# Differential attention with a quantised FFN on eight cores: projection by matrix with V first, the first head from pieces, out-projection beside the last scores, FFN three tiles behind

**Profile.** One profiled execution on the slowest core, in us unless ns is written; L12 is line 12 of the kernel. 1 busy time (PEld: TensorE's weight loads), 2 busy tenths in 40 slices (PEclk: granted clock), 3 DMA queues, 4 the chain that ended last, 5 costly groups with the idle time before them and its releaser, 6 DMA issues.

```text
span 2585.3 us, 32551 instructions; the slowest of 8 cores (2473.3 to 2585.3 us)
## 1 busy us (share of the span) xinstructions
PE 2309.1 (89%) x10240; PEld 1014.7 (39%) x10240; DVE 1447.4 (56%) x2225; ACT 1243.2 (48%) x2274; POOL 63.1 (2%) x122
## 2 busy tenths in 40 slices
PE   5999979798989997979998988898987649999995
PEld 2444434343434443434443433343433214444442
DVE  0255646454646654646555554555655626777776
ACT  0155646465646665646655555555655811111111
POOL 0000000000000000000000000000000010000000
PEclk9889989899989999989998999898999979999998
DMA  9537494949494867686596859685777583444432
GB/s 159 86 68 122 83 108 80 102 78 118 78 112 85 129 86 111 89 99 108 92 95 90 99 95 90 93 101 89 118 137 145 104 267 82 132 107 104 116 96 66
DMA packets 687766, 272.67 MB, mean 105 GB/s; under 512 B 668400, under 2 KB 668400, under 8 KB 682736
## 3 DMA queue, kind: packets, MB, share of 16 engines
q1 hardware_dynamic: 670608, 201.38, 47.2%
q0 software_dynamic: 16992, 69.21, 17.6%
HBM read 148.91 MB, written 25.17 MB: 67 GB/s over the span
## 4 chain that ended last, share of the span: by engine, by line
PE 60%; DVE 12%; SPq 12%; DMA 9%; issue 3%; ACT 3%; DVEq 0%; POOL 0%; ACTq 0%; POOLq 0%
PE psP L187 35%; PE psS L206 13%; SPq L150 12%; PE psO L218 8%; DMA vv<-vt 3%; DMA dt<-p 3%; PE psS L399 2%; DVE p L291 2%; DMA xw<-xT 2%; ACT dump L441 2%; DMA oc<-osc 1%; PE psP L419 1%; DVE tf L530 1%; DVE xr L535 1%; DVE f L533 1%
## 5 line engine op out<-in xcount | busy, mean ns | idle before, releaser
L260 ACT ACTIVATE p<-psS 128x1024 bf16<-128x1024 f32 x1024 | 1047.6, 1026 | 800.5 <-PE psS L206 658.3
L187 PE MATMUL psP<-xw,wr 128*128 128x512 bf16 x5120 | 1315.1, 391 | 55.3 <-DVE vt L274 27.9
L187 PEld LDWEIGHTS psP<-xw,wr 128*128 128x128 bf16 x5120 | 511.6, 100 | 704.3 <-issue 175.8
L206 PE MATMUL psS<-qk 128*128 128x512 bf16 x2048 | 628.5, 389 | 137.4 <-ACT p L260 137.1
L291 DVE SCALAR_TENSOR_TENSOR p<-p,gg 128x2048 bf16<-128x2048 bf16 x256 | 602.0, 2352 | 27.0 <-DVE p L289 0.5
L206 PEld LDWEIGHTS psS<-qk 128*128 128x128 bf16 x2048 | 199.6, 99 | 404.6 <-issue 196.5
L218 PE MATMUL psO<-dt,vv 128*128 128x512 bf16 x1024 | 271.8, 390 | 36.0 <-DMA dt<-p 35.8
L274 DVE CAST qk<-psP 128x512 bf16<-128x512 f32 x256 | 175.7, 686 | 213.4 <-PE psP L187 213.1
L399 PE MATMUL psS<-xw,oc 128*128 128x512 bf16 x1024 | 228.5, 385 | 20.8 <-DMA oc<-osc 20.8
L282 DVE TENSOR_TENSOR ss<-acc 128x2 f32<-128x2 f32 x256 | 40.3, 157 | 364.3 <-ACT p L260 364.3
L441 ACT ACTIVATE dump<-xr 128x1024 bf16<-128x1024 f32 x64 | 67.6, 1057 | 351.4 <-DVE xr L535 261.8
(11 more groups left out here) (39 smaller groups left out, 467.4 us busy)
## 6 DMA issues: line engine op xcount, KB each, us to landing
wr<-wqkv POOLq DMA_DIRECT2D x80, 512.0 KB, 11.8
xr<-x SPq DMA_DIRECT2D x16, 1024.0 KB, 5.5
out<-xr SPq DMA_DIRECT2D x16, 1024.0 KB, 5.2
xw<-xT POOLq DMA_DIRECT2D x4, 2048.0 KB, 48.7
osc<-ot SPq DMA_DIRECT2D x64, 128.0 KB, 2.7
xw<-wo POOLq DMA_DIRECT2D x16, 512.0 KB, 9.5
oc<-osc SPq DMA_DIRECT2D x16, 512.0 KB, 7.0
wf<-wffn POOLq DMA_DIRECT2D x16, 512.0 KB, 15.0
```

The source lines that it names most:

```text
L187: mm = te.matmul(psP[:, (g % 2) * 512:(g % 2) * 512 + 512], wr[:, (i % WSLOTS) * 2048 + c * 128:(i % WSLOTS) * 2048 + (c + 1) * 128], xw[: ...
L206: mm = te.matmul(psS[k % 2][:, n * 512:(n + 1) * 512], q, qk[h % 2][:, k0:k0 + 512], start=True, stop=True)
L260: sc.activation(out, psS[k % 2][:], AF.Exp, scale=INV_SQRT_HD, accum_out=acc[:, (s % 4) * 4 + j:(s % 4) * 4 + j + 1]).then_inc(sEXP, 1)
```

**Timings so far.**

| | before |
|---|---|
| time, median of 3 | 2570.19 us (2567.63 to 2604.11) |
| profiled execution, span of the slowest core | 2585.3 us |
| spans of the 8 cores | 2473.3 to 2585.3 us |
| granted TensorE clock of the slowest core | 0.941 |
| TensorE matmul busy | 2309.1 us (89%), 10240 matmuls |
| VectorE / ScalarE busy | 1447.4 us (56%) / 1243.2 us (48%) |
| exponentials (128x1024) | 1024, 1026 ns each, and 197 ns each for reading the sum |
| DMA | 272.67 MB, mean 105 GB/s |

**Computes.**

```python
attn1 = softmax(q1 @ k1.T / sqrt(128)); attn2 = softmax(q2 @ k2.T / sqrt(128))
out = concat_heads((attn1 - lam[h] * attn2) @ v) @ o_w.T
x = layernorm(x + out)
q, scale = int8_per_token(x)                      # absmax / 127 per token
f = float16(float32(q @ weight.T) * scale * w_scale + bias)
x = layernorm(x + f)
```

**Modification.** The projection loops over the matrices outside and the token blocks inside, V first; V is transposed after step 4 of the head before its own, not after step 14. The weight loads are issued as each matrix ends. The first head accumulates five groups at once in eight banks from quarter pieces of x and of its weights. PV runs eight steps behind, not six. For the last head V comes last, inside that head's own steps 1, 2, 3 and 5, and two out-projection tiles run in eight more of its steps. wo is cast to bf16 in DRAM during the heads and read from there. The FFN runs three tiles behind the out-projection, its weights lie partly in xw and the slots, the last tile is handled in quarters, and osc is laid out by token tile, so that a tile is loaded in rows of 4 KB.

```diff
-PVLAG = 6
+PVLAG = 8
...
+V, Q1, K1, Q2, K2 = range(5)
+KINDS = [[V, Q1, K1, Q2, K2]] * (H - 1) + [[Q1, K1, Q2, K2, V]]
+PV_STEPS15 = (0, 4, 8, 12)
+V_STEPS15 = (1, 2, 3, 5)
+O_STEPS15 = (6, 7, 9, 10, 11, 13, 14, 15)
+O_ORDER = ([(q, c) for q in range(3) for c in range(15)] + [(q, 15) for q in range(3)]
+           + [(q, c) for q in range(3, 8) for c in range(16)])
...
+def matrix_end(i):
+
+    h, m = i // NM, i % NM
+    return (NB - 1) * NM + m + 1 if h == 0 else GPH * h + NB * (m + 1)
...
+            def group(g):
+
+                h, r = g // GPH, g % GPH
+                if h == 0:
+                    return 0, r % NM, r // NM, banks[(g + 4) % 8]
+                return h, r // NB, r % NB, psP[:, (g % 2) * 512:(g % 2) * 512 + 512]
...
-                wload(0)
-                xload(0)
-                for i in range(1, NM):
-                    wload(i)
-                for tb in range(1, NB):
-                    xload(tb)
+                def wcast(c):
+                    g.dma_start(out=wob_d[c], in_=wo_d[c]).then_inc(sWOB, 16)
+
+                wr0 = wr[:, 0:NM * 2048].rearrange("p (m f) -> p m f", m=NM)
+                for n in range(NB * NP):
+                    tb, p = n // NP, n % NP
+                    if n >= 2:
+                        g.wait_ge(sX[n - 2], 16)
+                    g.dma_start(out=xw[:, tb * 8192 + p * 2048:tb * 8192 + (p + 1) * 2048],
+                                in_=xt_d[tb][:, p * 2048:(p + 1) * 2048]).then_inc(sX[n], 16)
+                    if tb == 0:
+                        g.dma_start(out=wr0[:, :, p * 512:(p + 1) * 512],
+                                    in_=w0_d[p].rearrange("p (m f) -> p m f", m=NM)).then_inc(sW0[p], 16)
                 wload(5)
                 wload(6)
                 for i in range(WSLOTS, H * NM):
-                    old = i - WSLOTS
-                    g.wait_ge(sPJ, GPH * (old // NM) + (NB - 1) * NM + old % NM + 1)
-                    g.wait_ge(sW[i % WSLOTS], 16 * (i // WSLOTS))
+                    g.wait_ge(sPJ, matrix_end(i - WSLOTS))
                     wload(i)
+                    if i % 3 == 0 and 24 <= i < 24 + 3 * NC_:
+                        wcast(i // 3 - 8)
+                g.wait_ge(sWOB, 16 * NC_)
+                for c in range(6):
+                    g.wait_ge(sPJ, matrix_end(73 + c))
+                    g.dma_start(out=wo_sb(c), in_=wob_d[c]).then_inc(sWO[0], 16)
...
-                    sy.wait_ge(sEV, GPH * h + (NB - 1) * NM + 1)
+                    if h == 0:
+                        sy.wait_ge(sEV, (NB - 1) * NM + 1)
+                    elif h < H - 1:
+                        sy.wait_ge(sEV, GPH * h + NB)
+                    else:
+                        sy.wait_ge(sEV, GPH * H)
...
-                    if s % NT == NT - 2 and s // NT + 1 < H:
+                    if s % NT == 4 and s // NT + 1 < H - 1:
                         vtrans(s // NT + 1)
-                    if s % 4 == 3 and s >= PVLAG + 1:
-                        owrite((s - PVLAG - 1) // 4)
-                for b in range((NSTEP - PVLAG - 1) // 4 + 1, NB * H):
-                    owrite(b)
+                    if s == S15 + 4:
+                        vtrans(H - 1)
...
-                for u in range(GPH * NC_):
-                    proj(0, u)
-                for s in range(NSTEP):
+                def early_out(q, c):
+                    i, n = q // 4, q % 4
+                    if c == 0:
+                        if n == 0:
+                            te.wait_ge(sOCP[i], 16)
+                        if q == 0:
+                            te.wait_ge(sOE, BLK15)
+                        elif q < 3:
+                            te.wait_ge(sEV, GPH * H)
+                        else:
+                            te.wait_ge(sZ, q - 2)
+                    if q == 0 and c in (0, 6, 10, 14):
+                        w = (0, 6, 10, 14).index(c)
+                        te.wait_ge(sWO[w], (96, 64, 64, 32)[w])
+                    if c == NC_ - 1:
+                        te.wait_ge(sOE, BLK15 + 1)
+                    mm = te.matmul(
+                        (O1, P0, P1)[q % 3],
+                        ot[:, i * 128:(i + 1) * 128] if c == NC_ - 1 else oc[i % 2][:, c * 128:(c + 1) * 128],
+                        wo_sb(c)[:, n * 512:(n + 1) * 512],
+                        start=(c == 0), stop=(c == NC_ - 1))
+                    if c == NC_ - 1:
+                        mm.then_inc(sA, 1)
+
+                for tb in range(NB):
+                    for p in range(NP):
+                        te.wait_ge(sX[tb * NP + p], 16)
+                        if tb == 0:
+                            te.wait_ge(sW0[p], 16)
+                        for m in range(NM):
+                            for c in range(4 * p, 4 * p + 4):
+                                proj(tb * NM + m, c)
+                for s in range(S15):
                     h, qt = s // NT, s % NT
+                    per = 5 if h + 1 < H - 1 else 4
                     for j in range(4):
                         score(s, j)
-                        if h + 1 < H:
-                            for u in range(qt * 20 + j * 5, qt * 20 + j * 5 + 5):
-                                proj(h + 1, u)
+                        for u in range((qt * 4 + j) * per, (qt * 4 + j + 1) * per):
+                            proj(GPH * (h + 1) + u // NC_, u % NC_)
                         if s >= PVLAG and (s - PVLAG) % 4 == 0:
                             for kt in range(4 * j, 4 * j + 4):
                                 pv((s - PVLAG) // 4, kt)
-                for b in range((NSTEP - PVLAG - 1) // 4 + 1, NB * H):
-                    for kt in range(NT):
-                        pv(b, kt)
+                for qt in range(NT):
+                    s = S15 + qt
+                    for j in range(4):
+                        score(s, j)
+                        for r in range(4):
+                            if qt in PV_STEPS15:
+                                pv((s - PVLAG) // 4, 4 * j + r)
+                            elif qt in V_STEPS15:
+                                proj(LASTG + 16 + V_STEPS15.index(qt), 4 * j + r)
+                            else:
+                                q, c = O_ORDER[O_STEPS15.index(qt) * 16 + 4 * j + r]
+                                early_out(q, c)
...
-                        if j == 1 and s >= PVLAG + 1 and (s - PVLAG - 1) % 4 == 0:
+                        if j == 0 and s >= PVLAG + 1 and (s - PVLAG - 1) % 4 == 0:
...
-                for s in range(NSTEP):
+                for s in range(S15):
                     h, qt = s // NT, s % NT
+                    per = 20 if h + 1 < H - 1 else 16
                     if s >= 1:
                         combine(s - 1)
-                    if h + 1 < H:
-                        for grp in range(qt * 20 // NC_, (qt + 1) * 20 // NC_):
-                            evac(GPH * (h + 1) + grp)
-                combine(NSTEP - 1)
+                    for grp in range(qt * per // NC_, (qt + 1) * per // NC_):
+                        evac(GPH * (h + 1) + grp)
+                combine(S15 - 1)
+                for qt in range(1, 6):
+                    combine(S15 + qt - 1)
+                    if qt in V_STEPS15:
+                        evac(LASTG + 16 + V_STEPS15.index(qt))
...
+                pv(BLK15 + 2)
+                outproj(2)
+                pv(BLK15 + 3)
+                outproj(3)
+                for k in range(NT - 1):
+                    ffn(k)
+                    if k + 4 < NT:
+                        outproj(k + 4)
+                ffn_last()
...
+                for qt in range(6, NT):
+                    combine(S15 + qt - 1)
+                    for q in Q_DONE.get(qt, ()):
+                        add_x(q // 4, q % 4)
+                combine(NSTEP - 1)
+                quantise(0)
+                add_x(2, 0)
+                add_x(2, 1)
+                quantise(1)
+                add_x(3, 0)
+                add_x(3, 1)
+                quantise(2)
+                for k in range(NT):
+                    add_ffn(k)
+                    finish(k)
+                    if k + 3 < NT:
+                        quantise(k + 3)
+                    if k + 4 < NT:
+                        add_x(k + 4, 0)
+                        add_x(k + 4, 1)
```

More of the change, by code:

```diff
@@ L23 @@
 NM = 5
+NP = 4
 GPH = NB * NM
+LASTG = GPH * (H - 1)
 NSTEP = H * NT
+S15 = (H - 1) * NT
 WSLOTS = 7
-PVLAG = 6
+PVLAG = 8
+BLK15 = NB * (H - 1)
 INV_SQRT_HD = 1.0 / np.sqrt(128.0)
@@ L33, with pieces, pieces_before, squares_before @@
 INV127 = 1.0 / 127.0
+V, Q1, K1, Q2, K2 = range(5)
[5 more added lines that the diff above has]
+           + [(q, c) for q in range(3, 8) for c in range(16)])
+Q_DONE = {9: (0, 1, 2), 10: (3,), 11: (4,), 13: (5,), 14: (6,), 15: (7,)}
+WO_SLOTS = (3, 4, 5, 6, 0, 1)
+WF_SLOT = 2
+LN_ORDER = [(1, 0), (1, 1), (1, 2)]
+for _k in range(13):
+    LN_ORDER += [(2, _k), (1, _k + 3)]
+LN_ORDER += [(2, 13), (2, 14), (2, 15)]
```

(247 more changed lines are left out.)

279 lines of the change are left out of this document (135 added, 144 removed).

**Outcome.** Change in run time: -9.9%.

| | before | changed |
|---|---|---|
| time | 2567.63 to 2604.11 us | 2323.58 and 2331.95 us |
| profiled execution, span of the slowest core | 2585.3 us | 2322.0 us |
| spans of the 8 cores | 2473.3 to 2585.3 us | 2304.1 to 2322.0 us |
| granted TensorE clock of the 8 cores | 0.941 to 0.961 | 0.983 to 0.987 |
| TensorE matmul busy | 2309.1 us (89%) | 2229.1 us (96%) |

The ratio of the times is 0.9014, 95% interval 0.8906 to 0.9121: about 10% faster.

A forecast was written before the change was run, and what follows sets the result against it. TensorE was taken to bound the kernel, with 2,181 us of matmuls. Savings of 140 + 17 + 30 + 30 + 18 = 235 us, less some 10 given back, took 2,570 to 2,345 us, range 2,260 to 2,420.

The forecast's parts named there:

- heads: stalls and low clock at each head's end: At each head's end, two thirds of TensorE's 117 us wait, other waits and low clock go: about 140 us saved.
- first head from pieces: At the start TensorE waits 27.4 us for x; pieces let it start on a quarter: 17 us saved.
- work moved into the last head: V and out-projection matmuls fill TensorE's hole in the last head: 41 us less elsewhere, some 30 kept.
- boundary and tail together: Boundary idle time shrinks from 45 us to 15; FFN lag and quartered last tile save some 18 of 27 us.
- copy of wo, denser DMA: The extra copy of wo through memory and denser DMA give some 10 us of the gain back.
- PV lag: TensorE's wait for dt before the PV blocks, counted in the heads' sum: 20 us saved.
- The rival: Dense matmuls hold the clock at 0.81 over the whole kernel: 2,690 us; chance of slower 0.02.

**Why the prediction was right, and where its terms were off.**

The main cause of the gain is that the weight loads no longer come in a burst at each head's end. Before, the five loads of a head were issued within 22 us, because with the token blocks outside all five matrices come free together; the transpositions that empty ScalarE's buffers then took 24.4 us to land in place of 4.4, ScalarE waited, and TensorE behind it. With matrix-major order, spread loads and early V put alone into the kernel before, it took 2,395 us against 2,590. With the loads bunched again in the changed kernel it took 2,463 us against 2,324, with V transposed late again 2,319, and with both 2,520: the burst alone costs some 139 us, and a late V adds some 55 us to that, but nothing without a burst. The Trainium skill states (page "DMA: Bandwidth & Descriptors", section "Issuing engines are not separate DMA queues") that DMAs started by different engines run on the same 16 DMA engines and interleave. The traces agree: loads issued by GpSimd raised the landing of transpositions issued by the sync engine from 4.4 to 24.4 us.

| step of the prediction | foretold, us | measured, us |
|---|---|---|
| heads: stalls and low clock at each head's end | 140 | 195 |
| first head from pieces | 17 | 21, of which 11 from the pieces |
| work moved into the last head | 30 | 20 |
| boundary and tail together | 48 | 21 |
| copy of wo, denser DMA | -10 | not seen |
| time | 2,345 | 2,324 |

That the total is so near is partly luck: the heads gave 55 us more than foretold, the last head, the boundary and the tail 37 us less, and the 10 us given back were not to be seen. The two profiled executions close without a remainder, with 202 us for the heads (from the first score to the first score of the last head it took 219.4 us less, of which 17 are matmuls that moved to later stages): 21 + 202 + 20 + 21 is the 263 us between their spans. The 195 us are what that part measured alone.

*Heads, mis-sized.* The mechanism named was right (loads, V and the next head's work meet at each head's end). Of TensorE's 117 us behind ScalarE I took away two thirds, and with 27 us behind VectorE's casts, 20 us behind dt and 20 us of clock said about 140 (the parts add up to 145). Nearly all of the wait went, and the clock gave more: between 300 and 1700 us alone 132 us of idle time and 35 us of lower clock were won. The share of two thirds stood on nothing; the wait hung on one cause and went with it.

*PV lag, misplaced.* The 20 us are TensorE's wait for dt before the PV blocks, which I counted to the heads. Of its 35.8 us only 1.3 lie between 300 and 1900 us; 9.7 lie from 1900 us to the end of the last head but one, 14.2 in the last head and 10.6 behind it. With the lag of eight steps the changed kernel has none of it.

*Start, half of it luck.* Pieces of x were to take 17 us off the 27.4 that TensorE waits there. The first score starts at 90.3 us, not at 110.9, but the wait fell only to 16.7 us (now for pieces of the weights), so the pieces gave some 11 us. The other 10 are clock: core 3, the slowest in the profile before, ran at 0.81 from 60 to 180 us, and on the six cores that had 1.00 there the first score started at 100.5 to 102.8 us. What stays at the start confirms the main cause: at the end of head 0 all matrices still end together, five loads go out from 87.5 to 91.0 us, and the V transposition issued beside them is slow. From the chain of waits of the changed kernel (start, us, what):

```profile
87.87 24.66 DMA vv<-vt
```

TensorE idles for 12.9 us for it.

*Last head, mis-sized.* It was to take 41 us of work, V's last projection and two out-projection tiles, from elsewhere into ScalarE's shadow, and to keep 30 of them. (The 41 us that its own scores and PV blocks cost TensorE are right: the trace has eight score matmuls a step, 2,048 in 256 steps, and not the 16 that the section on the kernel before names.) From its first score to its last it took 89.3 us before (1982.1 to 2071.4) and takes 110.8 now (1742.1 to 1852.9), so 41 - 21.5 = 19.5 us are kept. The reason is the same mechanism, made anew: GpSimd's timeline of the changed kernel there shows

```profile
1753.19 2.27 POOL L479 DMA_DIRECT2D xw<-wob  x4 [8.61 <-PE psP L277]
1758.47 2.62 POOL L479 DMA_DIRECT2D xw<-wob  x4 [3.02 <-PE psP L277]
1763.97 1.07 POOL L479 DMA_DIRECT2D xw<-wob  x2 [2.88 <-PE psP L277]
1765.13 1.05 POOL L482 DMA_DIRECT2D xr<-x  x2
1766.18 1.07 POOL L476 DMA_DIRECT2D xw<-wffn  x2
```

fourteen loads in 14 us, and the windows of the changed kernel around them (us, busy (x instructions) of PE, PEld, DVE, ACT, POOL; clock, DMA share, GB/s):

```profile
1743.00:1765.00 22.00, 21.72 (x102) 9.70 (x101) 16.71 (x28) 17.77 (x33) 7.39 (x13) 1.00 1.04 235
1765.00:1783.00 18.00, 1.22 (x6) 0.42 (x5) 2.90 (x2) 1.46 (x3) 2.16 (x5) 0.61 1.04 278
1783.00:1853.00 70.00, 62.69 (x272) 27.17 (x271) 43.49 (x70) 51.23 (x94) 3.20 (x6) 0.93 1.01 175
```

For 18 us every engine stands nearly still: ScalarE waits 17.8 us for dt, and TensorE 16.8 us for ScalarE. No run undid this burst alone, so its price is argued from these rows. That a burst does this in the last head is shown: in the kernel before with the heads' part put in, the sixteen loads of wo went out within 20 us in place of fours 30 to 35 us apart, and TensorE waited 31.5 us there.

*Boundary and tail, mis-sized.* From the last score to the end it took 513.9 us before and 469.1 now. Of these 44.8 us, 27.3 are the two out-projection tiles that moved into the last head (128 matmuls of 0.213 us), and one PV block of 16 matmuls (3.4 us) came in, so 21 us are left of the 48 foretold. TensorE's waits there, in the kernel before:

```profile
PE psS L399 <- DMA oc<-osc: 20.8, 2, 13.3
PE psP L419 <- DMA qT<-qb: 12.8, 1, 12.8
PE psO L218 <- DMA dt<-p: 10.6, 1, 10.6
```

and in the changed kernel:

```profile
PE psS L617 <- DVE xr L766: 9.8, 1, 9.8
PE psP L637 <- DVE tf L804: 7.9, 1, 7.9
PE psO L597 <- ACT ot L668: 5.7, 1, 5.7
```

The waits for oc, qT and dt are gone, but others on VectorE and ScalarE took their place: 23.4 us in all where there were 44.2. Windows show the two terms apart (columns as above). The boundary, first in the kernel before and then in the changed one:

```profile
2060.00:2140.00 80.00, 44.60 (x172) 17.76 (x172) 24.12 (x39) 15.84 (x30) 9.50 (x18) 0.81 0.84 245
1852.90:1932.90 80.00, 64.41 (x275) 27.80 (x274) 43.57 (x83) 15.10 (x36) 8.33 (x14) 0.87 0.64 169
```

It was to shrink from 45 us of idle time to 15. What is left is as foretold, 15.6 us; what it set out from was misread. TensorE was idle for 35.4 us there, 31.4 of the 86 us from the last score on, and only with the low clock are some 43 lost (172 matmuls, 37 us of work, in 80 us). The tail, the last 86 us of either kernel:

```profile
2499.30:2585.30 86.00, 59.30 (x262) 25.96 (x260) 58.04 (x109) 13.85 (x28) 0.00 (x0) 0.85 0.19 62
2236.00:2322.00 86.00, 62.70 (x281) 27.61 (x278) 63.32 (x121) 13.91 (x32) 0.00 (x0) 0.90 0.25 86
```

Here 18 of 27 us of idle time were to go, by the FFN's lag and the last tile in quarters; 3 went (26.7 to 23.3). The wait of 12.8 us for qT became one of 7.9 us behind VectorE, and from the last matmul to the end it still takes 15.4 us, 13.9 before.

*The rival.* The strongest way to be slower was named as dense matmuls at a granted clock of 0.81 throughout, 2,690 us. In the profiled execution the eight cores held 0.983 to 0.987.

*The copy of wo and denser DMA.* Between 300 and 1700 us TensorE has next to no idle time with the copy of wo (0.0 us) or without it (0.5 us, in the kernel before with the heads' part alone), and the DMA share did not rise (0.70 and 0.66 after 0.72 and 0.70). The 10 us given back for it are not to be seen.

**What to carry to other kernels.**

When a wait recurs at each turn of an outer loop, lay the issue times of the loads beside it: buffers that come free together make a burst of loads, and transfers on which another engine depends land late beside it, here from 4.4 to 24.4 us although another engine issued them. Spreading the releases, here by the loop order and the waits of the loads, can be worth more than moving any single transfer earlier. Loads gathered in a new place, as at the last head here, make the same stall there, so every group of loads that a change moves is to be checked against the transfers that engines wait for in that stretch.

**What the runs showed of the hardware.**

- In the kernel before, two of the eight cores (2 and 3) ran dense matmuls at a granted clock of 0.81 from 60 to 180 us (154 matmuls in 40 us), while the six others had 1.00 there (183 to 187). In the profiled execution of the changed kernel no core has such a stretch between 20 and 1900 us; what set it off was not tried.
- In a stall the granted clock falls as well: 0.61 between 1765 and 1783 us, where TensorE is busy for 1.2 of 18 us. Of the 167 us won between 300 and 1700 us, 35 us were clock and not waiting.
- Not only the landing of a transposition suffers beside a burst, but its issue too: the sync engine spends 2.0 us at the median of the kernel before to issue one transposition of 128x2048 bf16 elements, and 11.3 and 18.2 us on the two that it issued between 953 and 983 us, beside the five loads.
